# A cross-attention and quantised feed-forward block on one core: the order of the calls on four engines is rewritten

## The diff under test

The four lists of calls are put into another order. The helpers, the instructions, their waits and the buffers are the same ones. No call is added or dropped, and none changes its engine.

```diff
@@ GpSimd
+            add_grid_up(1)
             add_grid_up(0)
             subtract_up(0)
-            add_grid_up(1)
...
-            subtract_up(4)
             subtract_down(0)
             add_grid_up(5)
+            subtract_up(4)
...
+            rstd2_of(0)
             subtract_x(0)
-            rstd2_of(0)
...
@@ ScalarE
+            scale_up(0)
             evac_k(0)
             evac_q(0)
-            scale_up(0)
...
@@ VectorE
             peak_of_up(1)
+            peak_of_up(2)
             reciprocal_up(1)
...
             peak_of_t(3)
-            add_grid_x(3)
+            scale_y(0)
             reciprocal_t(3)
...
             scale_y(1)
-            peak_of_t(6)
             grids_t(5)
+            scale_y(2)
+            add_grid_t(5)
...
+            scales_t(7)
             add_grid_t(6)
-            scales_t(7)
-            scale_y(2)
-            add_residual(2)
+            grids_last(0)
             scale_y(3)
-            grids_last(0)
+            scale_y(4)
             add_grid_last(0)
...
@@ TensorE
             gates(4)
+            down(0)
             ups(4)
...
+            gates(7)
             down(1)
+            down(2)
             ups(7)
...
             transpose_t(6)
             down(5)
+            down(6)
             transpose_last(0)
             transpose_last(1)
-            down(6)
             down_last(0)
             down_last(1)
-            keep_busy(2)
```

More of the change, by code:

```diff
@@ L444, in _ @@
             add_eps2(0)
+            rstd2_of(0)
             subtract_x(0)
-            rstd2_of(0)
             rowscale_of(0)
-            rowscale_of(1)
             scatter(0)
             scatter(1)
+            scatter(2)
+            subtract_x(1)
+            scatter(3)
+            rowscale_of(1)
+            scatter(4)
             add_eps2(1)
[L452 to L455, removed]
             subtract_x(2)
-            scatter(4)
             scatter(5)
             subtract_t(0)
-            yscale_of(1)
+            yscale_of(0)
             rstd2_of(1)
             rowscale_of(2)
+            yscale_of(1)
             rowscale_of(3)
             subtract_t(1)
-            yscale_of(2)
             subtract_x(3)
             subtract_t(2)
+            subtract_t(3)
+            yscale_of(2)
             yscale_of(3)
             yscale_of(4)
-            subtract_t(3)
             yscale_of(5)
+            add_residual(0)
             subtract_t(4)
+            add_residual(1)
+            subtract_t(5)
             yscale_of(6)
[L474 to L477, removed]
             subtract_t(6)
             subtract_last(0)
+            yscale_of(7)
             add_residual(3)
@@ L626, in _ @@
             exps(0)
+            scale_up(3)
             exps(1)
             evac_k(1)
-            scale_up(3)
             evac_attT(0)
@@ L637, in _ @@
             scale_down(0)
+            exps(2)
+            evac_up(0)
             dequantise(1)
-            evac_up(0)
-            exps(2)
+            centre_x1(0)
             exps(3)
-            centre_x1(0)
             evac_up(1)
@@ L674, in _ @@
             evac_tT(0)
+            silu(4)
             scale_t(2)
-            silu(4)
             scale_t(3)
@@ L1030, in _ @@
             peak_of_t(1)
+            grids_t(0)
             reciprocal_t(1)
-            grids_t(0)
+            add_grid_t(0)
             scales_t(1)
+            hidden(2)
+            peak_of_t(2)
+            grids_t(1)
             grids_x(3)
-            add_grid_t(0)
-            grids_t(1)
-            hidden(2)
             add_grid_t(1)
-            peak_of_t(2)
+            add_grid_x(3)
             hidden(3)
@@ L1043, in _ @@
             peak_of_t(3)
[L1044 removed]
+            scale_y(0)
             reciprocal_t(3)
+            scales_t(3)
             grids_t(2)
[L1047 removed]
             add_grid_t(2)
+            grids_t(3)
             hidden(4)
             peak_of_t(4)
[L1051 removed]
+            add_grid_t(3)
             reciprocal_t(4)
[L1053 removed]
             scales_t(4)
             hidden(5)
[L1056 removed]
             peak_of_t(5)
             grids_t(4)
+            add_grid_t(4)
             reciprocal_t(5)
[L1060 removed]
+            hidden(6)
             scales_t(5)
[L1062 removed]
+            peak_of_t(6)
             scale_y(1)
[L1064 removed]
             grids_t(5)
+            scale_y(2)
+            add_grid_t(5)
             reciprocal_t(6)
[L1067 removed]
+            hidden(7)
             scales_t(6)
[L1069 removed]
             peak_of_t(7)
+            add_residual(2)
+            reciprocal_t(7)
             grids_t(6)
[L1072 removed]
+            scales_t(7)
             add_grid_t(6)
[L1074 to L1076 removed]
+            grids_last(0)
             scale_y(3)
[L1078 removed]
+            scale_y(4)
             add_grid_last(0)
@@ L1082, in _ @@
             subtract_last(1)
-            scale_y(4)
             scale_y(5)
```

85 lines of the change are left out of this document (41 added, 44 removed).

## What the kernel has to compute

```python
# x: (4, 256, 256), ctx: (4, 256, 128)
q, k = ctx @ Wq.T + bq, ctx @ Wk.T + bk
attention = softmax(q @ k.T, axis=-1)
x = x + layernorm(x) @ attention.T            # einsum('bln,bmn->blm')
h = layernorm(x)                              # rows = 1024 tokens
qx, sx, sc = quantise(h[:, up_index])         # one scale a row, fp8 values
g = (qx*sx) @ dequant(w_gate).T * sc
u = (qx*sx) @ dequant(w_up).T * sc            # weights: one fp8 scale a row
t = silu(g) * u                               # (1024, 704)
y = quantised_linear(t[:, down_index], w_down)
x = x + y
```

## Where the time went without the edit

| | |
|---|---|
| median of 3 runs | 88.43 us |
| the profiled execution | 88.46 us |
| its span in the trace | 86.6 us |
| busy: PE / DVE / ACT / POOL | 70.0 / 72.1 / 55.9 / 52.8 us |
| TensorE's mean granted clock | 0.961 of full |
| DMA over the span | 6.94 MB, 80 GB/s |

### Its profile

One profiled execution on the slowest core, in us unless ns is written; L12 is line 12 of the kernel. 1 busy time (PEld: TensorE's weight loads), 2 busy tenths in 40 slices (PEclk: granted clock), 3 DMA queues, 4 the chain that ended last, 5 costly groups with the idle time before them and its releaser, 6 DMA issues. The chain is left out here.

```text
span 86.6 us, 1408 instructions
## 1 busy us (share of the span) xinstructions
PE 70.0 (81%) x415; PEld 54.6 (63%) x415; DVE 72.1 (83%) x172; ACT 55.9 (65%) x109; POOL 52.8 (61%) x66
## 2 busy tenths in 40 slices
PE   5959694979945699983899998798879987483998
PEld 5732344558624588652898878685867965251587
DVE  1045489998999999998999999999999989999340
ACT  0603799877989798999869854479170973652200
POOL 4000007949995798586887889986571867626900
PEclk9999999999999858999999999999999999999759
DMA  1899999300000000000000010600000010110331
GB/s 9 314 409 394 292 402 395 117 0 0 0 0 8 0 8 0 0 0 0 30 30 30 30 38 15 181 4 0 0 0 0 0 64 0 61 64 4 121 121 61
DMA packets 5239, 6.94 MB, mean 80 GB/s; under 512 B 656, under 2 KB 3600, under 8 KB 5232
## 3 DMA queue, kind: packets, MB, share of 16 engines
q1 hardware_dynamic: 4464, 5.45, 18.3%
q10 hardware_dynamic: 576, 1.05, 3.2%
q0 software_dynamic: 192, 0.36, 1.4%
HBM read 5.44 MB, written 1.41 MB: 79 GB/s over the span
## 5 line engine op out<-in xcount | busy, mean ns | idle before, releaser
L405 POOL TENSOR_TENSOR q_t<-sum_t,grid_t 128x704 bf16<-128x704 f32 x7 | 10.7, 1530 | 5.1 <-DVE sum_t L908 3.6
L384 POOL TENSOR_TENSOR sum_w<-sum_w,grid_w 128x512 f32<-128x512 f32 x5 | 5.8, 1163 | 11.6 <-DVE grid_w L776 11.6
L1197 PE MATMUL up_ps<-w_hi,qxT 128*128 128x352 f32 x32 | 10.7, 337 | 2.1 <-DVE t_sb L882 2.1
L1197 PE MATMUL gate_ps<-w_hi,qxT 128*128 128x352 f32 x32 | 10.8, 338 | 1.9 <-issue 1.8
L1197 PE MATMUL up_ps<-w_lo,qxT 128*128 128x352 f32 x32 | 10.3, 322 | 0.0
L1197 PE MATMUL gate_ps<-w_lo,qxT 128*128 128x352 f32 x32 | 10.3, 322 | 0.0
L908 DVE SCALAR_TENSOR_TENSOR sum_t<-t_sb,s_t,grid_t 128x704 f32<-128x704 f32 x7 | 9.1, 1294 | 0.5 <-issue 0.4
L590 ACT ACTIVATE grid_t<-t_sb,s_t 128x704 bf16<-128x704 f32 x7 | 6.2, 881 | 4.3 <-DVE s_t L767 4.3
L597 ACT ACTIVATE tT<-bank_b 128x768 bf16<-128x768 bf16 x7 | 5.6, 804 | 4.8 <-PE bank_b L1227 4.8
L818 DVE TENSOR_REDUCE peak_w<-wup_sb 128x4 f32<-128x1024 f32 x3 | 3.6, 1216 | 5.4 <-DMA wup_sb<-w_gate_up_dram 5.4
L1197 PEld LDWEIGHTS up_ps<-w_hi,qxT 128*128 128x128 f32 x32 | 6.0, 188 | 3.2 <-issue 2.3
(11 more groups left out here) (110 smaller groups left out, 190.4 us busy)
## 6 DMA issues: line engine op xcount, KB each, us to landing
wup_sb<-w_gate_up_dram ACTq DMA_DIRECT2D x4, 256.0 KB, 4.9
xT<-x_t_dram SPq DMA_DIRECT2D x2, 512.0 KB, 8.9
x_sb<-x_dram SPq DMA_DIRECT2D x4, 256.0 KB, 10.1
out_dram<-o_sb SPq DMA_DIRECT2D x8, 128.0 KB, 1.7
wdn_sb<-w_down_dram SPq DMA_DIRECT2D x1, 704.0 KB, 9.4
ctx_sb<-ctx_t_dram SPq DMA_DIRECT2D x2, 256.0 KB, 5.2
wup_sb<-w_gate_up_dram SPq DMA_DIRECT2D x2, 256.0 KB, 5.4
wdnT_in_order<-wdnT_order SPq DMA_DIRECT2D x1, 320.0 KB, 3.0
```

The source lines that it names most:

```text
L384: nc.gpsimd.tensor_tensor(sum_w[:, k], sum_w[:, k], grid_w[:, k], ALU.add).then_inc(sum_w_done[k], 1)
L405: nc.gpsimd.tensor_tensor(q_t[:, i % 2], sum_t[:, i % 2], grid_t[:, i % 2], ALU.subtract)\
L1197: last = nc.tensor.matmul(ps[:, h, 0:IH], qxT[:, b, c, j * P:(j + 1) * P].bitcast(F32R), w[:, c, a, h * IH:(h + 1) * IH].bitcast(F32R), st ...
```

## Timing with the edit

Faster: a run takes 6.4% less time than it did.

The changed kernel takes **83.01 us** (median of four runs, 82.54 to 83.26); the kernel before, timed beside it, 88.63 (88.36 to 88.93). The ratio is 0.936, 95% interval 0.930 to 0.942. The forecast was 84.3 with a range of 82.6 to 87.2. The profiled execution took 83.26, its span is 81.5, so 1.76 lies outside it. Against the quicker executions of the old order in the last set (86.93 to 88.09), none of which stands in this one, the ratio is 0.945 (0.936 to 0.955).

A forecast was written before the change was run, and what follows sets the result against it. VectorE was taken to bound the kernel, through idle and held time. From 88.46, front -1.85, loop -0.54, tail -1.87 and after it -0.64 give -4.90, so 83.6; one new hold, +0.73, makes 84.3 us, range 82.6 to 87.2.

The forecast's parts named there:

- Points 1, 2 and 4: Front: third `peak_w` into the idle 1.45, -1.21; third `s_w` there too, -0.31; `subtract_up(4)` behind `subtract_down(0)`, -0.28.
- Point 3: Front: layer-norm statistics of both first batches back to back, so `rstd` is ready before `residual(0)`: -0.26.
- Point 5: Front: earlier VectorE finds `attend(2)`, `attend(3)` and `centre_x1(3)` not quite done: +0.21 for all three, bounds 0 and 0.78.
- The three waits: Loop: `scale_y(0)` for down weights 0.45, `hidden(5)` for `silu(5)` 0.55, `scale_y(1)` and `scale_y(2)` for `down(1)`, `down(2)` 0.3; sum +1.3.
- point 6: Loop: two held `sum_t` freed by new scatter places and VectorE's order, -1.91; with two small holds, -2.31.
- Points 9, 10, 11: Tail: `scale_y(2)` gone, -0.47; last tile's `s_t` before a held `sum_t(6)`, -0.43; `add_residual(2)` made before `q_t`, -0.97.
- point 12: Tail: `down(6)`, 0.92, leaves the path before `down_last`, set against new holds: 0, bounds -0.9 and +1.2.
- The added hold: VectorE sums may start inside a GpSimd instruction; one new hold, +0.73, taken on top of 83.6.
- Holds in step: Rival: `add_grid_t(i)` meets `subtract_t(i-1)` in each of tiles 1 to 6, +4.8 on 83.6 + 1.9, about 90; 7%.
- Down weights late: Rival: last scatter starts at 50.4 as before, `scale_y(0)` waits until 57.5 instead of 55.1: +2.3, 86.6; 10%.
- TensorE's clock: Rival: `attend(2)`, starting 1.3 earlier, may fall inside the stretch of about half granted clock: up to +1.9, 86.2; 13%.
- In-order waits: Rival: three new waits last a whole product each, 4.1 instead of 1.3, plus a fourth hold: +3.3, 87.6; 10%.

The follow-up runs named there:

- the last set: Runs on one chip: kernel before 88.44, changed kernel unchanged 82.82, changed kernel with three calls moved 82.31, eleven warm-up matmuls in old order 88.11, in new 81.60.
- third-peak run: Changed kernel with the third weight peak, its reciprocal and scale moved back behind the first `spread_of_z` on VectorE: 86.25 us, ratio 0.979.
- the run with the old scatters: Changed kernel with GpSimd's order between `rowscale_of(0)` and `subtract_t(0)` as before: 82.29 us, ratio 0.936.
- the run with TensorE's old end: Changed kernel with `down(6)` behind the last transposes and the third pair of zero matmuls at the very end again: 83.95 us, ratio 0.953.
- VectorE's old end alone: Changed kernel with `scales_t(7)`, `scale_y(2)` and `add_residual(2)` moved back behind `add_grid_t(6)` on VectorE: 84.09 us, ratio 0.961.
- loop mix: Kernel before with the new order only between `hidden(0)` and `grids_t(5)`, scatters included: 90.17 us, no ratio.
- the three mixes: Kernel before with only one stretch in the new order: front 87.43 us, loop 90.17 us, tail 85.35 us.

## Review

### Why the prediction was right, point by point

**Front** (forecast -1.85, measured -1.68). Points 1, 2 and 4 came as written: the peaks and `s_w` in the gap, `sum_d` unheld. Point 3 was priced at 0.26 and gave 0.11, since `rstd` is still waited for, 0.15. From the first maximum to `residual(0)` the time fell from 10.49 to 8.92, -1.57 for -1.78 by points 1 to 3; the first maximum itself came 0.35 later, with the later context. Point 5, three new waits for 0.21, is not seen: VectorE's timeline has no idle bracket (they start at 0.15) between `residual(0)` at 20.39 and `scale_y(0)` at 55.77. What I missed is `s_x` at 42.41, +0.46 against the 0.30 of before. Two reservations. Point 1 depends on the execution: TensorE's first product took 2.05 in the trace before and 1.10 in two of the other traces of the old start, where the first maximum comes at 9.87 and 9.90 instead of 11.12, with hidden(0) at 43.44 and 44.10. The new order is nearly indifferent to it (maximum at 10.92 to 11.58, hidden(0) at 42.1 to 43.2 in the traces that have the whole new front), so its gain at the front is 1.6 to 2.7 against the slow start of the trace before and 0.3 to 2.0 against the quick ones; the 1.68 is one draw. And the third-peak run puts the three calls at 2.3, for the 1.52 of points 1 and 2.

**Loop** (forecast -0.54, measured -0.20). VectorE's busy time between the two marks goes from 25.01 to 24.04, its idle time from 0.96 to 1.73. Forecast were -1.84 busy and +1.3 idle, so two errors partly cancel. Busy: the two sums give 1.91 as predicted; `scale_y(2)` takes 0.47, and the sum at 63.38 is held 0.45: -0.99, measured -0.97. Of the "two small holds, 0.4" 0.2 went (`sum_x` beside `q_t`, 1.07 at 56.75 before, 0.88 now), and rows of a few hundredths on the other side took it back. Idle: the old wait of 0.39 ahead of a `sum_t` at 69.57 is gone, which the forecast didn't have. The three waits: 0.72 for a forecast 0.45, 0.33 for 0.55, 0 for 0.3, together 1.05 for 1.3. The weights landed later than the 54.1 I gave, at 54.8, and not for the reason of the rival: the last scatter came at 47.52, earlier than my 48.0, but it took 4.1 until the read-back could start. What failed is an attribution in point 6. I gave the first hold's end to the scatters' place together with VectorE's order; the run with the old scatters shows that it goes without their new place, which costs the `s_x` hold.

**Tail** (-1.87, measured -2.41). The number is near, but half of it came in another way than forecast. The end of VectorE's last `q_t` (L926, at 79.69 before and 76.78 after) cuts the tail in two. Up to it VectorE decides: 8.96 before, 7.93 after, -1.03. Points 9, 10, 11 are there (`scale_y(2)` gone, `sum_t(6)` unheld, 1.39 to 0.41), but the new holds that point 12 foresaw (1.15 for 0.62, 1.04 for 0.90) take 0.67 back. Behind it TensorE decides: 3.52 before, 2.14 after, -1.38, where the forecast has nothing but the 0.9 in the bounds of point 12. Of these `down(6)` gives 0.43 at full clock, by the run with TensorE's old end (2.57). The other 0.95 lie between that run and the kernel before, whose granted clock is 0.76 and 0.50 there; 0.53 of them are `down_last` alone, 1.57 for 1.04. I had not counted the clock, since I took its fall at the end as given. That the clock made good what the new holds took is luck.

**After the last add** (-0.64, measured -0.81). Ten matmuls for twelve, at full clock 2.50 instead of 3.82, put them below the transfer, and the transfer is the floor.

**The added hold.** Of +0.73 the loop shows 0.45, at the `sum_t` of tile 4, and 0.09 at that of tile 5. The sum without it was 83.6, within 0.4 of the profiled 83.26. It was a fair bound and a bad centre: the 84.3 is 1.3 above the median of 83.01, inside the range.

**The rivals.** *Holds in step*: one of seven sums is above 1.2; it fell. What spoke against it, that a held add moves the next meeting, was not right for the old loop: its two holds come back in all four traces that have it, 2.12 to 2.13 and 1.68 to 1.69, in step with the lists. In all 14 traces a `sum_t` of 704 columns that starts inside a GpSimd subtraction or residual add ends 0.74 to 0.76 behind it (34 rows), so the price of a meeting is the rest of the GpSimd instruction less 0.2. The Trainium skill (SBUF — State Buffer, Who interferes with whom) says that a VectorE instruction with two SBUF inputs contends with a GpSimd instruction that reads SBUF. The trace after agrees at 63.38 (1.40) and 67.68 (1.04), which start inside a GpSimd add, and doesn't at 51.46: this sum starts inside `rstd`, a GpSimd power of four columns that reads SBUF as well, and takes 0.95. There the measurement decides. *Down weights late*: the weights came at 54.8, not 57; the wait is 0.72. *TensorE's clock*: `attend(2)` ran at 31.37 in 1.99 with the granted clock at 1.00. *In-order waits*: 1.05, not 4.1 (the rival's price was added up wrong: 4.1 - 1.3 and a hold of 0.73 are 3.5, not 3.3). *Nothing comes through*: no.

**Left open.** Why the granted clock falls in the tail of all four traces that have the old tail, and ahead of the last product in none of the ten others: VectorE's old end alone and TensorE's old end alone leave it at 1.00, so neither is enough, and no run isolates the cause. In three of the four it falls once more, near 30 us (before, and old order with eleven warm-up matmuls) or near 17 us (loop mix), and no wait on VectorE goes with it there; TensorE's busy time in 22 to 30 is 4.87 before and 4.82 after. Why the last scatter takes 4.1 in some executions and 2.2 in others, 2.8 to 3.4 in the three mixes. Why the loop mix timed 88.75 to 91.94 in three runs. Whether the best combination would be eleven warm-up matmuls with scatter 2 behind `subtract_x(1)`: it wasn't tried.

### What to carry to other kernels

In in-order lists compare the rows of one shape before asking what waits: an instruction that takes 2.13 where its like takes 0.95 is a stall that no idle time shows, and a call or two more ahead of it on the same engine can end it. Each such move makes new meetings, so look for the instructions with SBUF operands on both engines around the new place, and expect that part of the gain is given back there (here 1.3 promised, 0.5 kept). Work that is needed late belongs into the idle gap at the start; here that also made the kernel nearly indifferent to how quickly the first products run.

### What the runs showed of the hardware that was not expected

- Very small instructions are held as well: `s_x` (128x2, f32) takes 0.16 alone and 0.76 or 1.31 beside `q_x`; `s_w` (128x4) 0.17 alone and up to 0.95. `s_t` (128x1) took 0.14 or 0.15 in every row of all 14 traces, also beside a GpSimd subtraction.
- Which GpSimd instruction is beside it matters: `q_t`, `q_x` and the residual add hold `sum_t`; `rstd` (four columns, 1.0 us) and the issue of an indirect DMA (0.9 to 1.4 us) don't (0.94 or 0.95 in 20 rows). The small `s_x` does take longer beside the issue of an indirect DMA, 0.25 to 0.39, and ends 0.02 to 0.04 ahead of its end.
- The first product of TensorE after six warm-up matmuls takes 2.05 us in some executions and 1.10 in others of the same instruction, with the granted clock given as 1.00 in both (5.91 to 7.95 in the profiled run after, 5.43 to 6.53 in that of the same kernel again). After eleven it took 1.05 in one order and 1.36 in the other. The first scores took 3.78 instead of 1.99 in one trace, again with the clock given as 1.00, so the duration of the row counts, not the clock beside it.
- From the start of the last scatter to SyncE's read of it took between 2.2 and 4.1 us.
- The granted clock at the end is worth more than the number of zero matmuls: 0.53 of the 2.41 in the tail is the last product alone, and leaving out all ten matmuls behind it changes nothing (82.91).
